# State-space layer: output bias added by GpSimd, another order on TensorE and ScalarE, the MLP's second product in plain fp32 straight to rows of tokens

### What is the reference?

```python
x = x + 0.5 * _L0_ffn_ref(_layernorm(x, axis=-1), ...)
x = x + _L0_attn_ref(_layernorm(x, axis=-1), ...)      # this layer
x = x + 0.5 * _L0_ffn_ref(_layernorm(x, axis=-1), ...)
...
def _forward(x, ...):
    xn = _layernorm(x, norm1_w, norm1_b)
    g = xn @ gate_w + gate_b
    gate, gate_gate = jnp.split(g, 2, axis=-1)
    gate = jax.nn.silu(gate)
    gate_gate = jax.nn.silu(gate_gate)
    u = xn * gate @ state_w + state_b
    Bm = gate_gate @ state_w + state_b
    delta = jax.nn.softplus(jnp.mean(xn @ state_w + state_b, axis=-1, keepdims=True))
    deltaA = jnp.exp(-delta)
    deltaB_u = delta * Bm * u
    y = _selective_scan(deltaA, deltaB_u)    # h = dA * h + dBu along the tokens
    ssm_out = y @ out_w + out_b
    x = x + ssm_out
    x2 = _layernorm(x, norm2_w, norm2_b)
    mlp = jax.nn.gelu(x2 @ mlp_w1 + mlp_b1, approximate=False) @ mlp_w2 + mlp_b2
    return x + mlp
```

### Which lines change?

- `states_out` loses the four K = 1 products that added `out_b`; GpSimd adds `out_b` to U's rows instead, and `mlp_b2` to X's rows.
- `g2` has the hidden values as the stationary operand and `mlp_w2` as the moving one, in plain fp32, sixteen products of 128 x 128 for a chunk, and writes rows of tokens. `split_mlp`, `low_hidden`, `mlp_out`, `turn_out` and the split of `mlp_w2` are gone.
- The gates' part has another order on TensorE, ScalarE and VectorE (gates of chunks 2 and 3 after the means of all chunks; on ScalarE after the first broadcast).
- The second normalization's turned chunks alternate between two banks, `g1` has other banks, and ScalarE and TensorE run `turn2`, `g1`, `g2` in another order.

Declarations are left out here (semaphores, the tiles `hh` and `hl`, the column `mlp_b2`).

```diff
...
-        w1h, w2h = wh[1][:, 0, :], wh[1][:, 1, :]
-        w1l, w2l = wl[1][:, 0, :], wl[1][:, 1, :]
+        w1h, w1l = wh[1][:, 0, :], wl[1][:, 0, :]
         UB = [(6, 7), (2, 3)]
         SSM_OUT = [5, 4, 5, 6]
+        G1_BANK = [1, 4, 2, 3]
+        X2_BANK = [0, 7]
         mlp_bias = nmax[:, 0, 0:HK]
         def ssm_dve_weights():
@@ -639,12 +637,10 @@
             link(nc.vector.reduce_sum(sbar[:, 1:2], stateb_row[:], AX_X))
             nc.vector.tensor_scalar(sbar[:, 1:2], sbar[:, 1:2], 1.0 / P, None, ALU.mult).then_inc(B["z_done"], 1)
             nc.vector.tensor_copy(w1h, mlp_w1[:]).then_inc(B["mlp_w"], 1)
-            nc.vector.tensor_copy(w2h, mlp_w2[:].rearrange("p m d -> p (m d)")).then_inc(B["mlp_w"], 1)
         def ssm_pool_weights():
-            for hi, lo, w in ((w1h, w1l, mlp_w1[:]), (w2h, w2l, mlp_w2[:].rearrange("p m d -> p (m d)"))):
-                nc.gpsimd.wait_ge(B["mlp_w"], 2)
-                nc.gpsimd.tensor_tensor(lo, w, hi.bitcast(F32), ALU.subtract).then_inc(B["mlp_w"], 1)
+            nc.gpsimd.wait_ge(B["mlp_w"], 1)
+            nc.gpsimd.tensor_tensor(w1l, mlp_w1[:], w1h.bitcast(F32), ALU.subtract).then_inc(B["mlp_w"], 1)
         def ssm_dve():
             norm_rows(LN_SSM, C - 1)
@@ -666,6 +662,7 @@
             def rows_after(c):
                 nc.vector.wait_ge(B["ssm_done"], c + 1)
+                nc.vector.wait_ge(B["u_b_ready"], c + 1)
                 sl = tiles(c)
                 nc.vector.tensor_tensor(U[:, sl, :], U[:, sl, :], bank[SSM_OUT[c]][:].rearrange("p (t d) -> p t d", d=P),
                                         ALU.add).then_inc(B["x1_ready"], 1)
@@ -674,31 +671,20 @@
             def low_x2(c):
                 nc.vector.wait_ge(B["x2_ready"], c + 1)
-                nc.vector.scalar_tensor_tensor(out=xTl[:, c, :], in0=bank[0][:], scalar=col("n2w"),
+                nc.vector.scalar_tensor_tensor(out=xTl[:, c, :], in0=bank[X2_BANK[c % 2]][:], scalar=col("n2w"),
                                                in1=xTh[:, c, :].bitcast(F32), op0=ALU.mult,
                                                op1=ALU.subtract).then_inc(B["x2_split"], 1)
-            def split_mlp(c):
-
-                q = c % 2
-                for m in range(HK):
-                    nc.vector.wait_ge(B["hf_ready"], HK * c + m + 1)
-                    nc.vector.tensor_copy(hh[:, q, m, :], hid[:, q * HK + m, :]).then_inc(B["mlp_hi"], 1)
-                    if m == 0:
-                        nc.vector.wait_ge(B["mlp_hi"], (HK + 1) * c + 1)
-                        nc.vector.tensor_tensor(hl[:, q, 0, :], hid[:, q * HK, :], hh[:, q, 0, :].bitcast(F32),
-                                                ALU.subtract).then_inc(B["mlp_hi"], 1)
-
             def finish_rows(c):
                 sl = tiles(c)
-                nc.vector.wait_ge(B["yt_done"], c + 1)
+                nc.vector.wait_ge(B["y_done"], c + 1)
                 nc.vector.wait_ge(B["xu_ready"], c + 1)
-                nc.vector.tensor_tensor(X[:, sl, :], X[:, sl, :], bank[7][:].rearrange("p (t d) -> p t d", d=P),
+                nc.vector.tensor_tensor(X[:, sl, :], X[:, sl, :], bank[5 + c % 2][:].rearrange("p (t d) -> p t d", d=P),
                                         ALU.add).then_inc(x_ready, 1)
                 x_done(c, C + c + 1, LN_MOE1)
-            for c in range(C - 1):
-                gate_rows(c)
+            gate_rows(0)
+            gate_rows(1)
             nc.vector.wait_ge(B["z_done"], 2)
             link(nc.vector.tensor_scalar(zs[:, 0], bank[7][:, 0:T], 1.0 / P, sbar[:, 1:2], ALU.mult, ALU.add))
@@ -724,7 +710,8 @@
                                            op1=ALU.add).then_inc(B["z_step"], 1)
             scan(0)
-            gate_rows(C - 1)
+            gate_rows(2)
+            gate_rows(3)
             scan(1)
             rows_after(0)
             scan(2)
@@ -734,14 +721,9 @@
             rows_after(2)
             low_x2(1)
             rows_after(3)
-            split_mlp(0)
             low_x2(2)
-            split_mlp(1)
             low_x2(3)
-            split_mlp(2)
-            finish_rows(0)
-            split_mlp(3)
-            for c in range(1, C):
+            for c in range(C):
                 finish_rows(c)
         def ssm_act():
@@ -776,75 +758,71 @@
             def high_x2(c):
                 nc.scalar.wait_ge(B["x2_turned"], c + 1)
-                nc.scalar.activation(xTh[:, c, :], bank[0][:], ACT.Copy, scale=col("n2w")).then_inc(B["x2_ready"], 1)
+                nc.scalar.activation(xTh[:, c, :], bank[X2_BANK[c % 2]][:], ACT.Copy, scale=col("n2w")
+                                     ).then_inc(B["x2_ready"], 1)
             def gelus(c):
                 if c == 0:
-                    nc.scalar.wait_ge(B["mlp_w"], 5)
+                    nc.scalar.wait_ge(B["mlp_w"], 3)
                 if c >= 2:
                     nc.scalar.wait_ge(B["y_done"], c - 1)
                 for m in range(HK):
                     nc.scalar.wait_ge(B["g1_done"], HK * c + m + 1)
-                    nc.scalar.activation(hid[:, (c % 2) * HK + m, :], bank[1 + m][:], ACT.Gelu,
+                    nc.scalar.activation(hid[:, (c % 2) * HK + m, :], bank[G1_BANK[m]][:], ACT.Gelu,
                                          bias=mlp_bias[:, m:m + 1]).then_inc(B["hf_ready"], 1)
-            def mlp_out(c):
-                nc.scalar.wait_ge(B["y_done"], c + 1)
-                if c >= 2:
-                    nc.scalar.wait_ge(B["yt_done"], c - 1)
-                nc.scalar.activation(yfm[:, c % 2, :], bank[5 + c % 2][:], ACT.Identity,
-                                     bias=col("mlp_b2")).then_inc(B["y_copied"], 1)
-
-            for c in range(C):
-                rows_of(c)
-                if c >= 1:
-                    gates(c - 1)
-                columns(c)
+            rows_of(0)
+            columns(0)
+            rows_of(1)
+            gates(0)
+            columns(1)
+            rows_of(2)
+            gates(1)
+            rows_of(3)
+            columns(2)
+            columns(3)
             nc.scalar.wait_ge(B["z_step"], 1)
             nc.scalar.activation(zs[:, 2], zs[:, 1], ACT.Exp, scale=-1.0).then_inc(B["z_step"], 1)
             nc.scalar.wait_ge(B["z_step"], 2)
             nc.scalar.activation(zs[:, 3], zs[:, 2], ACT.Ln, bias=1.0).then_inc(B["z_step"], 1)
             broadcasts(0)
-            gates(C - 1)
-            broadcasts(1)
-            broadcasts(2)
-            broadcasts(3)
+            gates(2)
+            gates(3)
+            for c in range(1, C):
+                broadcasts(c)
             rows2(0)
             high_x2(0)
             rows2(1)
+            high_x2(1)
             gelus(0)
-            high_x2(1)
             rows2(2)
+            high_x2(2)
             gelus(1)
-            high_x2(2)
             rows2(3)
-            mlp_out(0)
+            high_x2(3)
             gelus(2)
-            high_x2(3)
-            mlp_out(1)
             gelus(3)
-            mlp_out(2)
-            mlp_out(3)
         def ssm_pool():
             for c in range(C):
+                sl = tiles(c)
+                nc.gpsimd.wait_ge(B["xh_ready"], JT * c + JT)
+                nc.gpsimd.tensor_tensor(U[:, sl, :], U[:, sl, :], outb_row[:].unsqueeze(1).to_broadcast([P, JT, P]),
+                                        ALU.add).then_inc(B["u_b_ready"], 1)
+            nc.gpsimd.wait_ge(B["b2_row"], 16)
+            for c in range(C):
+                sl = tiles(c)
+                nc.gpsimd.wait_ge(B["u_rows"], JT * c + JT)
+                nc.gpsimd.tensor_tensor(X[:, sl, :], X[:, sl, :], stateb_row[:].unsqueeze(1).to_broadcast([P, JT, P]),
+                                        ALU.add).then_inc(B["xb_ready"], 1)
+            for c in range(C):
                 norm_factors(LN_MLP, c)
-
-            def low_hidden(c):
-                q = c % 2
-                for m in range(1, HK):
-                    nc.gpsimd.wait_ge(B["mlp_hi"], (HK + 1) * c + m + 2)
-                    nc.gpsimd.tensor_tensor(hl[:, q, m, :], hid[:, q * HK + m, :], hh[:, q, m, :].bitcast(F32),
-                                            ALU.subtract).then_inc(B["mlp_lo"], 1)
-
             for c in range(C):
-                low_hidden(c)
                 sl = tiles(c)
+                nc.gpsimd.wait_ge(B["xb_ready"], c + 1)
                 nc.gpsimd.wait_ge(B["x1_ready"], c + 1)
                 nc.gpsimd.tensor_tensor(X[:, sl, :], X[:, sl, :], U[:, sl, :], ALU.add).then_inc(B["xu_ready"], 1)
-                if c >= 3:
-                    norm_factors(LN_MOE1, c - 3)
-            for c in range(1, C):
+            for c in range(C):
                 norm_factors(LN_MOE1, c)
         def ssm_pe():
@@ -874,7 +852,7 @@
             def products(c):
                 nc.tensor.wait_ge(B["xg_ready"], c + 1)
-                nc.tensor.wait_ge(B["mlp_w"], 5)
+                nc.tensor.wait_ge(B["mlp_w"], 3)
                 if c == 1:
```

(87 more changed lines are left out.)

### What does the profiler show before the change?

The page is one execution under the profiler, slowest core; times in us unless marked ns, Lnnn a source line. Parts: engine busy times, 40 slices in busy tenths (PEclk is TensorE's granted clock), DMA queues, the critical chain, the costliest instruction groups (busy, mean ns, idle before and its releaser), DMA issues.

```text
span 864.4 us, 11310 instructions
## 1 busy us (share of the span) xinstructions
PE 609.3 (70%) x3316; PEld 473.8 (55%) x3316; DVE 512.2 (59%) x1426; ACT 348.7 (40%) x956; POOL 334.9 (39%) x430
## 2 busy tenths in 40 slices
PE   5188887389873677882389995257787767559997
PEld 4177877246653677772266883134454446336697
DVE  5745433746686443334787344987777794478532
ACT  2034443262621244341267514245555433246750
POOL 3167777511670477773500013554444341160000
PEclk9999999597985699997599996658877877869999
DMA  6821111300027011115400000000000000040001
GB/s 210 251 83 54 48 52 47 97 1 18 10 59 230 26 52 53 46 51 162 145 1 0 2 1 0 1 0 1 0 1 0 1 0 1 1 145 1 1 1 49
DMA packets 41106, 41.14 MB, mean 48 GB/s; under 512 B 5109, under 2 KB 30231, under 8 KB 41047
## 3 DMA queue, kind: packets, MB, share of 16 engines
q1 hardware_dynamic: 36054, 30.19, 11.4%
q0 software_dynamic: 4992, 10.23, 3.8%
HBM read 30.05 MB, written 10.35 MB: 47 GB/s over the span
## 4 chain that ended last, share of the span: by engine, by line
PE 39%; DVE 25%; POOL 16%; issue 8%; DMA 6%; ACT 5%; DVEq 0%; SPq 0%; ACTq 0%; POOLq 0%
POOL expert_outs L490 6%; POOL arena L486 6%; DMA arena<-expert_rows,arena 4%; PE bank L1363 3%; PE bank L1294 3%; PE bank L1373 3%; PE bank L505 2%; PE bank L1816 2%; PE bank L1817 2%; PE bank L1286 2%; PE bank L506 2%; PE bank L507 2%; PE bank L563 2%; PE bank L1801 2%; PE bank L1824 2%
## 5 line engine op out<-in xcount | busy, mean ns | idle before, releaser
L471 ACT ACTIVATE arena<-bank,arena 128x128 f32<-128x128 f32 x312 | 89.0, 368 | 153.6 <-PE bank L563 153.6
L486 POOL DMA_INDIRECT arena<-expert_rows,arena x78 | 76.2, 977 | 75.5 <-DVE arena L391 52.4
L490 POOL DMA_INDIRECT expert_outs<-arena x78 | 79.5, 1020 | 40.0 <-issue 20.2
L563 PE MATMUL bank<-arena 128*128 128x128 f32 x624 | 88.5, 288 | 1.4 <-DVE arena L403 0.7
L573 PE MATMUL bank<-arena 128*128 x624 | 86.1, 283 | 0.0
L563 PEld LDWEIGHTS bank<-arena 128*128 128x128 f32 x624 | 80.5, 202 | 2.8 <-DVE arena L403 2.5
L403 DVE COPY arena<-arena 128x644 f32 x78 | 43.7, 561 | 64.0 <-DVE arena L415 52.4
L573 PEld LDWEIGHTS bank<-arena 128*128 128x128 f32 x624 | 78.4, 197 | 0.5 <-issue 0.2
L257 POOL TENSOR_SCALAR rs<-mv 128x4 f32<-128x4 f32 x28 | 6.5, 233 | 170.3 <-DVE mv L241 170.3
L555 PE MATMUL bank<-ident,arena 128*128 128x128 f32 x78 | 25.8, 331 | 43.7 <-DMA arena<-expert_rows,arena 43.5
L505 PE MATMUL bank<-xTh,wh 128*128 128x256 f32 (+1 forms) x112 | 42.5, 380 | 18.6 <-DVE wl L1099 13.8
(11 more groups left out here) (290 smaller groups left out, 1521.6 us busy)
## 6 DMA issues: line engine op xcount, KB each, us to landing
arena<-in_L_ffn_w_dram SPq DMA_DIRECT2D x56, 256.0 KB, 4.7
expert_rows<-XH SPq DMA_DIRECT2D x16, 256.0 KB, 5.3
arena<-expert_outs SPq DMA_DIRECT2D x8, 512.0 KB, 6.6
arena<-expert_rows,arena POOLq DMA_INDIRECT x78, 2.5
expert_outs<-arena POOLq DMA_INDIRECT x78, 2.3
X<-in_L_attn_x_dram SPq DMA_DIRECT2D x4, 256.0 KB, 3.3
arena<-in_L_ffn_b_dram SPq DMA_DIRECT2D x16, 64.0 KB, 5.3
wraw<-in_L_ffn_w_dram SPq DMA_DIRECT2D x4, 256.0 KB, 7.4
```

The costliest lines, as they stand in the source:

```text
L471: nc.scalar.activation(hf[:, j % 2, m * P:(m + 1) * P], bank[j % 2][:, m * P:(m + 1) * P], ACT.Gelu, bias=wcur[:, j % 3, CH + m:CH + m + 1 ...
L486: nc.gpsimd.indirect_dma_start(xg[:, j % 4, :], None, xrows[k], rows_of(j, rows_in)).then_inc(S[f"got{j % 4}"], 16)
L490: nc.gpsimd.indirect_dma_start(yrows[k], rows_of(j, rows_i), yo[:, j % 4, :], None).then_inc(S[f"put{j % 4}"], 16)
L563: ins = nc.tensor.matmul(bank[j % 2][:, m * P:(m + 1) * P], wcur[:, j % 3, m * P:(m + 1) * P], xgT[:, j % 2, :], start=True, stop=True)
```

### How long did it take before?

| | |
|---|---|
| median of 3 executions | 868.8 us (866.54 to 870.94) |
| the profiled execution | 866.18 us; span of its profile 864.4 us |
| busy TensorE / VectorE / ScalarE / GpSimd | 609.3 / 512.2 / 348.7 / 334.9 us |
| state-space layer in the trace | from about 156 to about 260 us |
| TensorE busy, granted clock, 156 to 188 us | 20.04 of 32 us, 0.68 |
| the same, 188 to 208 us | 17.83 of 20 us, 0.91 |
| the same, 208 to 232 us | 20.67 of 24 us, 0.86 |
| the same, 232 to 252 us | 16.92 of 20 us, 1.00 |

### Did it help?

The edit saved 1.1% of the run time.

The changed kernel took 858.53 us (median of 4, 854.67 to 862.02) against 868.35 us before (median of 4): ratio 0.9886, 95% interval 0.986 to 0.9912, 9.8 us less. The profiled execution took 862.02 us with a span of 860.2 us, the slowest of the four.

The account below looks back on a forecast made before the run. TensorE was taken to set the pace from the second normalization's turned rows: about 7 us more work net of the bias, against about 10 us idle removed, ending near 255 instead of 257 us; about 2 us saved, 866.5 us, range 859.5 to 873.

Parts of the forecast that it names:

- One plain fp32 product of 128 x 128 takes 0.42 us at full clock: MLP's second product on TensorE: sixteen plain fp32 products take 6.7 us a chunk against 2.8 split, adding 15.6 us.
- Sixteen bias products, 0.41 us each, 6.6 us in all: State outputs on TensorE: removing the K = 1 products that add the output bias takes 6.6 us off the chain.
- The gaps of TensorE after 225 us go: MLP part: without the split and turns back, nearly all TensorE waits vanish; idle from 208 us on was about 10 us.
- The new order of the gates is nearly neutral: Before the first broadcast: means about 1 us earlier, against two gate chunks of 1.96 us each and a 1.28 us table load.
- a stall of the reordered gates: Rival at the gates: the reordering delays the first scan, about 6 us, giving 875 us; slower by over 0.5% had chance 0.19.
- a lower clock under the plain fp32 products: Rival in the MLP's second product: granted clock dips, about 6 us, giving 875 us; slower by over 0.5% had chance 0.19.

### Why was the prediction wrong?

The prediction said 866.5 us, about 2 us saved, in a range from 859.5 to 873; the kernel took 858.53, 9.8 us less than before. The main cause is that one product of the MLP's plain fp32 second product took 0.223 us and not the forecast 0.42, so doing without the split, and without the 8.7 us for which TensorE had waited around it, was a net gain. By parts run alone, each by its ratio to the kernel before: the MLP's part of the change (the plain product, its bias on GpSimd, the other banks and order) saves 9.2 us (0.9894, median 857.51 us), the output bias taken off TensorE 8.3 us (0.9904, median 859.4), and the new order of the gates gives 7.0 us of that back (1.0081, median 876.94 against 869.07). The three ratios multiplied give 0.988; the change measured 0.9886.

- **One plain fp32 product of 128 x 128 takes 0.42 us at full clock, so the second product takes 6.7 us a chunk and adds 15.6 us.** This was the step that failed most. Sixteen products took 3.57 us, 0.223 us each, so against 2.75 us for twelve split products four chunks add about 3.3 us. The 0.42 us had been read from rows in which every product stood between K = 1 bias products. With the bias product made full height the same rows fell to 0.22 us at the same clock. The Trainium skill, "FP8 and Floating Point Precision", section TensorE Precision Notes, says that true fp32 takes four passes through the array; 4 x 128 columns at 2.4 GHz would be 0.213 us, an estimate from that page, and the 0.223 us of the trace is close to it.
- **Sixteen bias products, 0.41 us each, 6.6 us in all.** The direction was right and the term too small, since it counted the bias product alone. Each bias product also doubled the product beside it: a state output of four fell from 3.3 to 1.0 us, 2.3 us a chunk and 9.2 us in TensorE's queue. The bias alone on GpSimd made the kernel 8.3 us faster. That it was the height and not the number of products is shown: with the gates' old order and the MLP's part of the change, the bias as a full-height product on TensorE took 851.53 us (ratio 0.9792), on GpSimd 848.61 us (0.9795), and as a K = 1 product 857.51 us (0.9894). The Trainium skill, "TensorEngine Tiling (Array Packing)", section Key Properties, says that changing the tiling mode drains TensorE. The trace fits that, with 0.42 against 0.22 us, if a product of one row counts as another mode; no run here names the mode.
- **The gaps of TensorE after 225 us go.** Right. Before, TensorE waited 8.7 us there, 5.0 of it for GpSimd's low parts of the hidden values and 3.1 for VectorE before the last turn; afterwards none, and it was busy for 20.23 us of 20.23 at full clock. From the second product to the router's first step it is 27.5 us instead of 40.5. At 0.42 us a product, 12.6 us more over the sixty-four, nearly all of this gain would have been used up. About 2 us of it come behind the last rows of the layer, from VectorE's last addition to the router's first step, 9.15 us before and 7.11 after: before, the router's last products ran at a granted clock of 0.50, which is 1.2 GHz (256.6 to 265.7 us), after TensorE had stood idle for 3.05 us up to 254.4; after the change they ran at 1.00 up to 253.4 us and then at a mean of 0.81 between the two levels (253.4 to 255.7 us). Whether the plain product alone, or also the other banks and the other order of this part, closed the gaps was not run apart.
- **"The new order of the gates is nearly neutral."** Wrong by 7 to 8 us. The prediction saw two delays, two chunks of gates run together ahead of the first broadcast and ScalarE's table load ahead of the second pair of state products, against means of the last chunk about 1 us earlier, and called the sum nearly nothing. The means came 1.8 us later (done 22.3 us after the layer's first turn, 20.5 before). It had priced a chunk of gates at 1.96 us, from a row at full clock; the four chunks before took 3.76, 1.96, 3.06 and 1.96 us. After the change the last two took 6.30 us at a granted clock of 0.57, so mostly at 1.2 of the 2.4 GHz. The work of TensorE up to the first broadcast is the same in both orders; it was busy with it for 20.32 us at 0.75 before, 25.73 us at 0.60 after. Then TensorE stood idle 3.41 us for ScalarE, which first copied the broadcast, loaded a table for 1.28 us and ran two of its next four activations. The second pair of state products started 34.4 us after the layer's first turn, against 24.8 before, and 26.8 with the old order put back. With that order back the kernel took 848.61 us. One rival of the prediction was a stall of the reordered gates, at 6 us; a delay of that size came, but beside gains that had been sized too low. The other, a lower clock under the plain fp32 products, did not: 1.00 throughout. The Trainium skill, "ScalarE: Activation LUTs", section What ACT_TABLE_LOAD costs, gives about 1.28 us for the load, and the trace agrees with 1.28. The 1.38 us of drain that it adds do not show here: the load starts 0.02 us after the last copy and the first activation 0.02 us after the load.

That the forecast was no further off is luck: the second product had been put 12.3 us too dear and the bias 2.6 us too cheap, and the 7 us of the gates, put at nothing, took back nearly half of that. By this estimate the sum is 8 us too long, as 866.5 against 858.53 is.

How the cost of the gates' order divides is only read from traces. With that order alone in the kernel before, 7.7 us are lost up to the second pair of state products: about 3.5 as the same products at a lower clock, 3.4 as the wait for ScalarE. Whether the order brings the lower clock is not shown: up to the first broadcast the two profiles with the new order have 0.60 and 0.68, five with the old order 0.74 to 0.77, and a sixth with the old order 0.64.

### What carries over to other kernels?

A price of a product is read from a run of like products at a known clock: rows in which tall and one-row products alternate, or that ran at half clock, price something else. A bias added by a K = 1 product cost here about 0.6 us with what it added to its neighbour, nearly three full-height products of 0.22; the identity times a repeated row gave the same sum for 0.22 us, and the kernel's time was the same within the noise as with the bias on another engine. A change made of several parts should be run part by part: here one part hid two fifths of what the other two gained, and without it the kernel takes 848.61 us instead of 858.53.

### What did the runs show of the hardware that was not expected?

- A K = 1 product between K = 128 products sets both apart by 0.42 us instead of 0.22, at a granted clock of 1.00; its weight load starts with it, where a full-height one starts 0.11 us ahead.
- The clock was often lower behind the K = 1 products: 0.56 from 196.4 to 199.5 us and 0.50 from 210.4 to 217 us before, against 1.00 from 187.08 to 215.45 us with the full-height product. It is no rule of these runs: with the bias on GpSimd and all else as before it was 0.79 from 200 to 216.65 us, and with full-height products, the gates' old order and the MLP's part of the change 0.50 from 208.6 to 211.6 us.
- In fp32 the second product needs no split and took 3.57 us a chunk, against 2.75 us for twelve reduced-precision products at the same clock, so the split was buying 0.8 us of TensorE a chunk for the work of two other engines.
